# Expert biases loaded early into memory of their own, and later weights in halves

## The edit

The biases get memory that nothing else uses, and their transfers are issued at the start behind the attention weights. Every load from place 4 on goes in two halves; up to place 14 two halves are in flight as before, from place 15 on three. Six semaphores count the halves in place of two.

```diff
         expo = sb("expo", [P, 1])
+        b1c = sb("b1c", [P, NPAIR, EP * B * HC])
+        b2t = sb("b2t", [E, C])
...
-        b1c = sb("b1c", [P, NPAIR, EP * B * HC])
...
-        b2t = sb("b2t", [E, C])
...
-        weights_in, halves_in = sem_list("weights_in", FREE_RUN), sem_list("halves_in", 2)
+        weights_in, halves_in = sem_list("weights_in", FREE_RUN), sem_list("halves_in", 6)
...
-        def whole_load(place):
-            m = place if place < RING else FREE_RUN + place - RING
-            return weights_in[m % FREE_RUN], 16 * (m // FREE_RUN + 1)
+        def half_load(place):
+            return halves_in[place % 6], 16 * (place // 6 + 1)
 
         def wait_loaded(pe, place):
-            if FREE_RUN <= place < RING:
+            if place < FREE_RUN:
+                pe.wait_ge(weights_in[place], 16)
+            else:
                 for k in range(2):
-                    pe.wait_ge(halves_in[k], 16 * (place - FREE_RUN + 1))
-            else:
-                pe.wait_ge(*whole_load(place))
+                    pe.wait_ge(*half_load(2 * (place - FREE_RUN) + k))
...
             sp.dma_start(pT[:, :, :], w_projT).then_inc(out_weights_in, 16)
+            sp.dma_start(b1c[:, :, :], b1T).then_inc(b1_in, 16)
+            sp.dma_start(b2t[:, :], b2).then_inc(b2_in, 16)
...
-                if not FREE_RUN <= n < RING:
-                    landed, count = whole_load(n)
-                    if n >= RING + FREE_RUN:
-                        sp.wait_ge(landed, count - 16)
-                    sp.dma_start(ring[n % RING][:, :], flat).then_inc(landed, 16)
+                if n < FREE_RUN:
+                    sp.dma_start(ring[n][:, :], flat).then_inc(weights_in[n], 16)
                     return
+                in_flight = 2 if n < RING else 3
                 for k in range(2):
-                    if n == FREE_RUN:
+                    part, place = slice(3 * HID // 2 * k, 3 * HID // 2 * (k + 1)), 2 * (n - FREE_RUN) + k
+                    if place >= in_flight:
+                        sp.wait_ge(*half_load(place - in_flight))
+                    else:
                         sp.wait_ge(weights_in[n - 2 + k], 16)
-                    else:
-                        sp.wait_ge(halves_in[k], 16 * (n - FREE_RUN))
-                    part = slice(3 * HID // 2 * k, 3 * HID // 2 * (k + 1))
-                    sp.dma_start(ring[n][:, part], flat[:, part]).then_inc(halves_in[k], 16)
+                    sp.dma_start(ring[n % RING][:, part], flat[:, part]).then_inc(half_load(place)[0], 16)
...
             sp.wait_ge(a_attention_done, 2)
-            sp.dma_start(b1c[:, :, :], b1T).then_inc(b1_in, 16)
-            sp.dma_start(b2t[:, :], b2).then_inc(b2_in, 16)
```

## The program it belongs to

```python
h = layernorm(tok_w[ids] + pos_w + type_w[types]) * gamma + beta    # (16, 128, 192)
h = h + attention(layernorm(h))        # 12 heads, landmark softmaxes, 6 steps of an iterative inverse
x = layernorm(h)
logits = einsum('bld,des->bles', l2norm(x), scale * l2norm(phi))    # 32 experts of 32 slots
d_w, c_w = softmax(logits, -1), softmax(logits over all slots)
slots = einsum('bld,bles->besd', x, d_w)
hid = gelu(einsum('besd,edh->besh', slots, w1) + b1)                # w1: 32 x 192 x 768
eo = einsum('besh,ehd->besd', hid, w2) + b2                         # w2: 32 x 768 x 192
h = h + einsum('bkd,blk->bld', eo, c_w)
```

## Baseline

| what | value |
| --- | --- |
| time, median of 3 runs | 180.42 us (180.24 to 181.57) |
| profiled execution: time, span of its slowest core | 178.36 us, 176.6 us |
| spans of cores 0 to 7 | 172.9, 173.2, 174.9, 172.9, 176.6, 172.6, 176.6, 174.9 us |
| granted TensorE clock, cores 4 and 6 | 0.981, 0.949 |
| busy, core 4: PE, DVE, ACT, POOL | 152.6 (86%), 105.6, 70.8, 39.7 us |
| hardware queue of the core's own transfers | 40.92 MB, 72.8% of 16 engines |
| instruction queue q8 | 19 packets, 0.31 MB, 0.8% |
| chain that ended last, core 4 | DMA 47%, PE 40%, issue 5%, DVE 3% |
| ring halves; whole ring loads, to landing | 5.0 us; 13.7 us (medians) |

### One profiled run, no edit

The page is one execution under the profiler, slowest core; times in us unless marked ns, Lnnn a source line. Parts: engine busy times, 40 slices in busy tenths (PEclk is TensorE's granted clock), DMA queues, the critical chain, the costliest instruction groups (busy, mean ns, idle before and its releaser), DMA issues.

```text
span 176.6 us, 5616 instructions; the slowest of 8 cores (172.6 to 176.6 us)
## 1 busy us (share of the span) xinstructions
PE 152.6 (86%) x2402; PEld 115.6 (65%) x2402; DVE 105.6 (60%) x237; ACT 70.8 (40%) x227; POOL 39.7 (23%) x59
## 2 busy tenths in 40 slices
PE   4919997999899997998965599997789999799992
PEld 4919886977788885435333587776478686477871
DVE  0683777476867846698689957999540433507101
ACT  2004699339476741137124152250724033151521
POOL 5541598255376401200250000000000000000000
PEclk9996999999999999999999699999999999999999
DMA  4599997876787867887899919999999999500001
GB/s 91 140 329 295 329 331 240 262 232 182 255 210 221 246 206 243 238 263 232 250 295 292 409 50 298 299 309 322 329 365 327 346 340 334 233 0 4 4 0 46
DMA packets 8041, 41.48 MB, mean 235 GB/s; under 512 B 1008, under 2 KB 2128, under 8 KB 5232
## 3 DMA queue, kind: packets, MB, share of 16 engines
q1 hardware_dynamic: 7920, 40.92, 72.8%
q0 software_dynamic: 96, 0.20, 0.5%
HBM read 40.92 MB, written 0.20 MB: 233 GB/s over the span
## 4 chain that ended last, share of the span: by engine, by line
DMA 47%; PE 40%; issue 5%; SPq 3%; DVE 3%; ACT 1%; ACTq 0%
DMA ring<-w_dram 40%; PE ps L1268 20%; PE ps L1247 11%; PE ps L1252 7%; DMA b1c<-b1T_dram 3%; PE ps L1283 3%; DMA h<-tok_w_dram,ids 2%; SPq L353 1%; DVE hp L972 1%; DVE hp L977 1%; DMA ids<-ids_dram 1%; ACT eo L688 1%; PE ps L1277 0%; SPq L339 0%; DVE y L1005 0%
## 5 line engine op out<-in xcount | busy, mean ns | idle before, releaser
L1268 PE MATMUL ps<-ring,hT 128*64 128x192 f32 x384 | 35.0, 337 | 5.1 <-issue 5.1
L1268 PEld LDWEIGHTS ps<-ring,hT 128*64 128x64 f32 x384 | 29.3, 141 | 10.5 <-issue 7.8
L662 ACT ACTIVATE hT<-hp 128x768 f32<-128x768 f32 x16 | 13.5, 844 | 48.9 <-DVE hp L977 48.9
L972 DVE STREAM_TRANSPOSE hp<-ps 128x768 f32<-128x768 f32 x16 | 15.6, 975 | 28.6 <-PE ps L1252 26.4
L1247 PE MATMUL ps<-ring,xs_high 128*32 128x192 f32 x512 | 24.4, 329 | 2.3 <-DVE hp L972 1.6
L1247 PEld LDWEIGHTS ps<-ring,xs_high 128*32 128x32 f32 x512 | 15.4, 109 | 10.2 <-issue 6.0
L1252 PE MATMUL ps<-ring,xs_low 64*32 64x192 f32 x512 | 15.1, 329 | 2.8 <-issue 2.8
L977 DVE TENSOR_TENSOR hp<-hp,b1c 128x768 f32<-128x768 f32 x16 | 16.2, 1016 | 0.6
L984 DVE STREAM_TRANSPOSE cwT<-dw 32x256 f32<-32x256 f32 x32 | 13.9, 436 | 1.0
L1252 PEld LDWEIGHTS ps<-ring,xs_low 64*32 64x32 f32 x512 | 8.0, 106 | 8.8 <-issue 8.4
L1109 PE MATMUL ps<-g 64*64 64x80 f32 x288 | 12.0, 232 | 0.8 <-DVE g L828 0.8
(11 more groups left out here) (144 smaller groups left out, 220.3 us busy)
## 6 DMA issues: line engine op xcount, KB each, us to landing
ring<-w_dram SPq DMA_DIRECT2D x21, 1152.0 KB, 13.7
ring<-w_dram SPq DMA_DIRECT2D x22, 576.0 KB, 5.0
phT<-phiT_dram SPq DMA_DIRECT2D x1, 768.0 KB, 8.2
phn<-phi_dram SPq DMA_DIRECT2D x1, 768.0 KB, 10.9
rows<-rows_dram SPq DMA_DIRECT2D x1, 576.5 KB, 4.8
wT<-w_qkvT_dram SPq DMA_DIRECT2D x1, 432.0 KB, 4.5
b1c<-b1T_dram SPq DMA_DIRECT2D x1, 192.0 KB, 5.7
out_dram<-y SPq DMA_DIRECT2D x2, 96.0 KB, 1.7
```

The costliest lines, as they stand in the source:

```text
L662: act.activation(hT[p % 4][:, :, :, :, :].rearrange("p e c b s -> p (e c b s)"), hp[p % 2][:, :, :].rearrange("p e n -> p (e n)"), ACT.Gel ...
L972: dve.transpose(hp[p % 2][:, :, :], ps[:, 2 * (p % 2):2 * (p % 2) + 2, 0:B * HQ]).then_inc(x_hiddenT, 1)
L1268: last = mm(ps[rows, OUT_BANKS[q % 2], C * e:C * e + C], hT[p % 4][:, e, c, :, :].rearrange("p b s -> p (b s)"), second_weights(p)[:, e, c ...
```

## Expected

Core 6, without a bias wait, was taken to set the gain: at most 2.44 us of gap plus 1.75 us behind it, 4.2 us, about three quarters counted, 3 us. Forecast 177.4 us, 8 times in 10 between 174.8 and 180.4.

## Timing with the edit

Change in run time: -2.8%.

| kernel | median | ratio to the kernel before, 95% interval |
| --- | --- | --- |
| before | 180.33 us (6 runs) | |
| after | 176.01 us (6 runs) | 0.9718 (0.9644 to 0.9792) |
| before, measured again later | 178.93 us (11 runs) | |
| after, beside it | 176.80 us (7 runs) | 0.9865 (0.9785 to 0.9946) |

The change makes the kernel faster by 1.4 to 2.8%.

The account below looks back on a forecast made before the run.

Parts of the forecast that it names:

- The bias wait: First transpose of the hidden units on core 4 stands 2.09 us behind late-issued biases; the change removes this wait outright.
- The gap before the first output group: TensorE stop no semaphore ends, 2.44 us on core 6, 4.01 on core 4; late code, to be shortened, not removed.
- The sum: Core 6 sets the gain: at most 2.44 us of gap plus 1.75 us behind it, 4.2 together; about 3 us expected.
- the slow group behind it: First output group on core 6 takes 5.80 us, a later one 4.05; at most 1.75 us to gain.
- The rate: Last 13 weight buffers need some 245 GB/s; three halves in flight lie between 233 and 344, near the upper figure.
- The way to end slower: Three halves move only 233 GB/s, last matmul groups wait, about 184 us; slower by over 1% given 0.07.

## Afterwards

### Why the prediction came true, and where its sum was off

**What made the kernel faster is the smaller number of weight bytes in flight.** With up to four whole buffers (4.7 MB) queued, TensorE stopped where its own code was late, at places 252 or about 753 instructions apart, 3.9 us a core. With three half buffers (1.8 MB) in flight the stops fell to 0.7 to 1.4 us. With these halves alone, biases late as before, the kernel took 176.1 us and a ratio of 0.978, against 0.972 and 0.987 for the whole change in two measurements; the stretch from the first hidden unit to the last output group was equally short (82.3 us, and 82.0 to 82.4). With eight halves in flight (4.7 MB) the gaps were back at 4.6 us a core and that stretch at 84.8 us, though the times of that kernel, 175.6 to 188.7 us, are too scattered to show it. That the gaps are code is read from counts and packet times; that depth makes them is shown by the runs.

**The bias wait.** The prediction said that VectorE's wait for the biases ahead of the first transpose goes, 2.09 us on core 4, and that a core without such a wait (core 6) sets the end. Both held. But it added wait and gap on core 4 (2.09 + 4.01 us), as if they were independent. With the biases early alone the gaps became longer, from 3.9 to 4.9 us a core in one run and 4.5 in the other. The stretch from the first hidden unit to the last output group became 1.8 to 2.0 us shorter on the mean core, yet no gain showed in the time: the fastest executions took 177.35 and 176.68 us beside 177.83 and 177.02 for the fastest of the kernel before. It looks as if work that starts sooner meets code that is no sooner there. And the cores late in attention, which mostly ended last, did not wait for the biases in the kernel before either.

**The gap before the first output group.** The prediction took this stop of TensorE for late code beside whole weight transfers, and said that it would be shortened, not removed. It was: 2.44 us on the slowest core before and 1.62 us on the slowest one after.

**The sum.** The forecast gain of 3 us stood on that first gap and the slow group behind it alone. This is the step that was mis-sized. On the slowest cores (6 before, 3 after) the stretch from the first hidden matmul to the start of the last output group shrank by 4.05 us, from 81.59 to 77.54:

| term | us |
| --- | --- |
| first gap, 2.44 to 1.62 | -0.82 |
| group behind it, 5.80 to 4.12 | -1.68 |
| three later gaps, 0.58 + 1.22 + 0.89 | -2.69 |
| the groups that they cut in two, each 0.4 to 0.5 longer for it | -1.38 |
| lower granted clock at 108 to 124 us | +2.51 |

The first two give 2.50 us of the 3 us forecast. The slow group goes with the gap: behind it the granted clock was 0.55, near TensorE's lower level, and 1.00 after. The prediction left the last three out. The later gaps, 4.07 us with the groups that they cut, were the larger part of the gain, and the lower clock took over half of that back. That 177.4 us predicted and 176.01 us measured lie close is in part luck: the terms left out come to 1.56 us together because they work against each other. The clock does not stand alone as the limit, either: measured again, the changed kernel had the upper level on four cores from 97 to 150 us, and there TensorE waited 1.5 to 2.7 us for VectorE instead.

**The rate.** The prediction had three halves in flight run near the 344 GB/s of whole loads; they ran at 272 to 314 GB/s at 125 to 150 us on the eight cores of two profiles, midway rather than near. That was enough, but hardly: the weights were still landing at 153 to 160 us, and in the repeat one core waited 2.4 us for them.

**The way to end slower** that the prediction named was three halves moving no more than two: 233 GB/s and 184 us. With two halves in flight throughout the kernel took 192.1 us: core 6 moved 213 GB/s, and behind its waits for weights the output groups took 5.8 to 6.5 us in place of 4.12, with the granted clock at 0.50, the lower level, from 165 to 170 us. The mechanism was right and sized too small.

**Why early biases add nothing on top of the halves** is explained in part. With the biases early the first two bias additions of VectorE meet GpSimd's scaling of the combine weights and take 2.18 and 1.67 us instead of 0.96 each, so that of 3.4 us of earlier start on core 0 (86.3 us beside 89.7 with the halves alone) 1.5 us are left at the fourth transpose (98.5 beside 100.0). VectorE is then busy 26.5 of 28 us (core 5, 97 to 125 us), and TensorE waits for it or runs at a lower clock. What takes the last 1.5 us was not isolated by a run.

The timeline of core 0 with the whole change, then with the halves alone, shows the additions (L974) and the GpSimd operations (L532):

```profile
86.76 4.50 POOL L532 TENSOR_TENSOR dw<-lg,fz 128x1024 f32<-128x1024 f32 x2 [15.05 <-PE ps L1218]
87.30 2.18 DVE L974 TENSOR_TENSOR hp<-hp,b1c 128x768 f32<-128x768 f32 x1
...
90.41 1.67 DVE L974 TENSOR_TENSOR hp<-hp,b1c 128x768 f32<-128x768 f32 x1
```

```profile
86.96 3.78 POOL L532 TENSOR_TENSOR dw<-lg,fz 128x1024 f32<-128x1024 f32 x2 [15.06 <-PE ps L1218]
...
90.70 0.96 DVE L974 TENSOR_TENSOR hp<-hp,b1c 128x768 f32<-128x768 f32 x1
...
92.58 0.96 DVE L974 TENSOR_TENSOR hp<-hp,b1c 128x768 f32<-128x768 f32 x1
```

The Trainium skill, "SBUF — State Buffer", section "Who interferes with whom", says that a VectorE instruction with two SBUF inputs contends with a GpSimd instruction that reads SBUF. The trace agrees: both engines' operations became longer side by side, and the transposes, which read PSUM, kept their 0.97 us.

### What to carry to other kernels

Where an engine stops in the middle of a run of like instructions and no semaphore ends the stop, count instructions between the stops and lay them beside the packets of the instruction queue: here the code came late while many bytes of weights were in flight. Then set the bytes in flight from both sides, few enough that the code comes in time (here 1.8 MB and not 4.7) and enough for the rate that the rest needs (two halves made the kernel 12.6 us slower than before, three just sufficed). A wait that the slowest core does not have is worth little, however long it is on the others.

### What the runs showed of the hardware

- TensorE's code is fetched during the run, about 253 instructions a packet (4804 matmuls and weight loads, 19 packets), and TensorE stopped for up to 4.0 us at a packet's end while four 1152 KB loads were queued.
- Three 576 KB loads in flight moved 272 to 314 GB/s a core, two moved 213 to 236 in the same part of the kernel, eight 313 to 337, with all eight cores loading.
- A matmul stage with hardly any stop (on core 2 TensorE was busy 26.00 of 26 us at 99 to 125 us) had a granted clock of 0.81, between the two levels, in one profile of the changed kernel: from about 109 to 122 us on cores 0 to 3, the four of one die, and on cores 4 to 7, those of the other, for some 10 us up to 114 or 117 us and again at 125 to 128 and 138 to 142 us. In another profile of the same kernel, where TensorE waited 1.5 to 2.7 us for VectorE on every core, little of it was seen; what decides between the two is open.
